# The last expert tile's second layer in a PSUM bank of its own, in a fused cross-attention and routed-FFN kernel

## The chip, the cores and the metric

The kernel runs on one core of one Trainium2 chip. The metric is the device time of one execution in microseconds (us). Engines are named as the profile names them: PE is TensorE (PEld its weight loads, PEldq the sequencer that feeds it), DVE is VectorE, ACT is ScalarE, POOL is GpSimd (POOLq its sequencer), SP is SyncE.

## What is computed

A gated cross-attention layer, then a gated feed-forward layer in which each token goes to one of eight experts. Cut to what matters here:

```python
x = x + tanh(g_xattn) * cross_attention(layernorm(x), ctx, ...)
# the routed feed-forward, 2048 tokens of width 256
n = layernorm(x)
expert_id = argmax(n @ wr + br)                 # one of 8
h = gelu(n @ w1[e] + b1[e])                     # 256 -> 1024, the first layer
y = h @ w2[e] + b2[e]                           # 1024 -> 256, the second layer
x = x + tanh(g_ffn) * y[the token's own expert]
```

## The kernel before

The tokens are sorted by expert into rows of a buffer in DRAM, and the routed layer then works through **NT = 23 tiles** of 128 rows, numbered 0 to 22, each with one expert. Five engines run the same software pipeline, written out by hand as `fbody(s, par)` for s = 0 to 27, where `par` is s % 2. In step s PE does the first layer of tile s-2 (L956) and the second layer of tile s-4 (L971), interleaved over eight chunks c of the hidden width; the transposes of a later tile (L924) come in between. So tile 20's second layer shares step 24 with the first layer of tile 22, the last one; tiles 21 and 22 have steps 25 and 26 to themselves, with 16 matmuls each (eight `wide` ones of 512 columns and eight `narrow` ones of 256).

Weights and hidden values are split in a high and a low fp16 part. Columns D to 2D of a second-layer bank hold the product of the high hidden part `hh` with the low weight part, columns 0 to D the rest. DVE adds the two halves into the row (L1277, which writes `rr`, and L1280, which writes `yo`); these two are called the evacuation of a tile below. POOL then scatters the 128 finished rows to the output with an indirect DMA (L602).

Semaphores set the order around the change. `f_y` counts the tiles whose second layer PE has finished, `f_yo` the tiles that DVE has evacuated, `f_last` the two halves of tile 22's `hl` (the low part of the hidden values; for this tile DVE makes `hh` and `hl` in halves, L1313 and L1315, with no part for POOL), `f_sc` the scatters that landed.

The eight banks of PSUM are `ps[0]` to `ps[7]`. In the routed layer banks 0 and 1 take the transposes of tile t in `ps[t % 2]` (read by ACT at L717 and DVE at L1287), banks 2 to 5 the first layer, and banks 6 and 7 the second layer, tile t in `ps[6 + t % 2]`. So a tile t writes the bank of tile t-2, and PE waits at L936 until `f_yo` says that tile t-2 is evacuated. DVE works in the order of its own program: in step 24 it makes `hh` and `hl` of tile 22, and only in step 25 does it evacuate tile 20, in step 26 tile 21, in step 27 tile 22. The functions that matter are `fbody` of PE (L928) and `fbody` of DVE (L1270).

Of the kernel before, what the change touches and what calls it, by code (L numbers as in the profile page):

```python
# [17 lines left out]
def gated_cross_attention_then_routed_ffn(nc, x, ctx_in, ind, g_attn, g_ffn, wq, wk, wv, wo,  # L18
                                          wr, br, w1, b1, w2, b2, out):
    B, NQ, D = x.shape  # L20
# [27 lines left out]
    NT = (NTOK + NE * (P - 1)) // P  # L48
# [20 lines left out]
    with ctx:  # L69
# [3 lines left out]
        def sem(name):  # L73
            return ctx.enter_context(nc.semaphore(name))
# [105 lines left out]
        def sbi(name, shape, dt):  # L180
            return inner.enter_context(nc.sbuf_tensor(name, shape, dt))
# [17 lines left out]
        hh = sbi("hh", [P, 2, FC, P], F16)  # L199
        hl = sbi("hl", [P, 2, FC, P], F16)  # L200
# [4 lines left out]
        ps = [ctx.enter_context(nc.psum_tensor(f"ps{i}", [P, 512], F32)) for i in range(8)]  # L205
# [96 lines left out]
        f_yo = sem("f_yo")  # L302
# [7 lines left out]
        def wait(eng, s, v):  # L310
            if not isinstance(v, int) or v > 0:
                eng.wait_ge(s, v)
# [31 lines left out]

        PAD_SPLIT = (3, 5)
        FIRST = 4

        def fhas(s, lag):
            return 0 <= s - lag < NT
# [387 lines left out]
        def _(pe):  # L737
            pe.wait_ge(consts, NCONSTS)
            for n, (kind, arg, who) in enumerate(fills):
# [3 lines left out]
                if kind == "ctxT":  # L743
                    pe.wait_ge(ld_ctx, 16)
                    for k in range(DK):
                        for b in range(B):
                            c = (k * B + b) * KEYS
# [169 lines left out]
            def part_of(e, at, n):  # L917
                return wflat[:, at:at + (NE - 1) * EXP + n][:, bass.ds(e * EXP, n)]

            def turned(t, k):  # L920
                if k == 0:
                    pe.wait_ge(f_xn, t + 1)
                    wait(pe, f_xl, t - 1)
                ins = pe.transpose(ps[t % 2][:, k * P:(k + 1) * P], xnf[:, t % 2, k * P:(k + 1) * P], ident[:, :])  # L924
                if k == DK - 1:
                    ins.then_inc(f_xt, 1)

            def fbody(s, par):  # L928
                if fhas(s, 0) and not fhas(s, 2):
                    for k in range(DK):  # L930
                        turned(s, k)
                if fhas(s, 4):
                    e_out = expert(s - 4)
                    if s < FPEEL:
                        pe.wait_ge(w_lo, 2 * e_out + 2)
                    wait(pe, f_yo, s - 4 - 1)  # L936
                if fhas(s, 2):
                    e_in = expert(s - 2)
                    if s < FPEEL:
                        pe.wait_ge(w_lo, 2 * e_in + 1)  # L940
                    if s - 2 >= COPIED:
                        pe.wait_ge(w_cp[par], 16 * ((s - COPIED) // 2))
                    pe.wait_ge(f_xl, s - 2 + 1)
                for c in range(FC):
                    half, low = c // (FC // 2), c % (FC // 2)
                    if fhas(s, 2):
                        t = s - 2
                        if low == 0:
                            wait(pe, f_ge, 2 * (t - 2) + half + 1)
                        dst = ps[2 + 2 * par + half][:, low * P:(low + 1) * P]  # L950
                        for k in range(DK):
                            at = k * F + c * P
                            high = w1c[:, par, at:at + P] if t >= COPIED else part_of(e_in, at, P)
                            low_part = part_of(e_in, WE + at, P)
                            for i, (w, r) in enumerate(((high, fxh), (high, fxl), (low_part, fxh))):
                                ins = pe.matmul(dst, w, r[:, par, k, :],  # L956
                                                start=(k == 0 and i == 0), stop=(k == DK - 1 and i == 2))
                        if low == FC // 2 - 1:
                            ins.then_inc(f_h, 1)
                    if fhas(s, 4):  # L960
                        t = s - 4
                        if t < NT - 1:
                            if c == 0:
                                pe.wait_ge(f_hl, t + 1)
                        elif low == 0:
                            pe.wait_ge(f_last, half + 1)
                        at = 2 * WE + c * 2 * D
                        wide = (ps[6 + par][:, :], hh[:, par, c, :], 2 * D)
                        narrow = (ps[6 + par][:, 0:D], hl[:, par, c, :], D)
                        for i, (dst, l, n) in enumerate((wide, narrow) if c < FC - 1 else (narrow, wide)):  # L970
                            ins = pe.matmul(dst, l, part_of(e_out, at, n), start=(c == 0 and i == 0),  # L971
                                            stop=(c == FC - 1 and i == 1))
                        if c == FC - 1:
                            ins.then_inc(f_y, 1)
                    if fhas(s, 0) and fhas(s, 2) and c in (6, 7):
                        turned(s, c - 6)
                if s == FPEEL - 1:
                    pe.wait_ge(w_lo, NP)
            fsteps(fbody)

        @block.vector
        def _(dve):
# [279 lines left out]
            def normal(t):  # L1263
                r = rr[:, t % RING, :]
                wait(dve, f_xt, t - 1)
                dve.wait_ge(ld_r[t % SEMS], 16 * (t // SEMS + 1))
                dve.tensor_scalar(xnf[:, t % 2, :], r[:, 0:D], r[:, D:D + 1], r[:, D + 1:D + 2],
                                  ALU.mult, ALU.add).then_inc(f_xn, 1)

            def fbody(s, par):  # L1270
                if fhas(s, 5):
                    t = s - 5
                    dve.wait_ge(f_pre, t + 1)
                    wait(dve, f_sc[t % OUTS], 16 * (t // OUTS))
                    dve.wait_ge(f_y, t + 1)
                    y = ps[6 + t % 2]
                    dve.scalar_tensor_tensor(rr[:, t % RING, 0:D], y[:, D:2 * D], gate_s[:, :],  # L1277
                                             rr[:, t % RING, 0:D], ALU.mult, ALU.add).then_inc(f_t1, 1)
                    dve.wait_ge(f_t1, t + 1)
                    dve.scalar_tensor_tensor(yo[:, t % OUTS, :], y[:, 0:D], gate_s[:, :],  # L1280
                                             rr[:, t % RING, 0:D], ALU.mult, ALU.add).then_inc(f_yo, 1)
                if s == 0:
                    normal(0)
                if fhas(s, 1):
                    t, r = s - 1, rr[:, (s - 1) % RING, :]
                    dve.wait_ge(f_xh, t + 1)
                    dve.tensor_tensor(fxl[:, 1 - par, :, :].rearrange("p k m -> p (k m)"), ps[1 - par][:, 0:D],  # L1287
                                      fxh[:, 1 - par, :, :].rearrange("p k m -> p (k m)"),
                                      ALU.subtract).then_inc(f_xl, 1)
                if s - 1 in AT_FSTEP:  # L1290
                    low_of_piece(AT_FSTEP[s - 1])
                if fhas(s, 1):
                    if t == 0:
                        dve.wait_ge(ld_b2, 16)
                    dve.wait_ge(f_xn, t + 1)
                    dve.scalar_tensor_tensor(r[:, 0:D],
                                             b2t[:, :, :].rearrange("p e d -> p (e d)")[:, bass.ds(expert(t) * D, D)],
                                             gates[:, 3:4], r[:, 0:D], ALU.mult, ALU.add).then_inc(f_pre, 1)
                    dve.tensor_copy(ids[:, t, :], r[:, D + 2:D + 3]).then_inc(f_id, 1)
                if s + 1 < NT:  # L1300
                    normal(s + 1)
                if 0 <= s - 2 < NT - 1:
                    t = s - 2
                    dve.wait_ge(f_ge, 2 * (t + 1))
                    wait(dve, f_y, t - 1)
                    dve.tensor_copy(hh[:, par, :, :], hid[:, par, :, :]).then_inc(f_hh, 1)  # L1306
                elif s - 2 == NT - 1:
                    t = s - 2
                    wait(dve, f_y, t - 1)
                    for half in range(2):  # L1310
                        c = slice(half * FC // 2, (half + 1) * FC // 2)
                        dve.wait_ge(f_ge, 2 * t + half + 1)
                        dve.tensor_copy(hh[:, par, c, :], hid[:, par, c, :]).then_inc(f_hh, 1)  # L1313
                        dve.wait_ge(f_hh, t + half + 1)
                        dve.tensor_tensor(hl[:, par, c, :], hid[:, par, c, :], hh[:, par, c, :],  # L1315
                                          ALU.subtract).then_inc(f_last, 1)
# [28 lines left out]
```

## Time and profile before

| | us |
|---|---|
| median of the runs (3: 350.77, 350.96, 351.61) | 350.96 |
| the profiled execution, its own time | 351.02 |
| span of the profiled execution, first to last instruction | 349.3 |
| mean granted TensorE clock of the execution, share of full | 0.991 |

The span is the stretch that the trace covers; 1.72 us of the execution's own time lie outside it. Moments such as 338.32 are microseconds from the start of the span. PE is busy in 93% of the span, and 8.10 us at the end (341.20 to 349.30) hold the last evacuation, the last scatter and the end of the program.

### The profile page before, as it was taken

What the parts mean: (1) busy time and instruction counts of PE and PEld (TensorE: products, weight loads), DVE (VectorE), ACT (ScalarE), POOL (GpSimd) and SP (SyncE); (2) the same over time, 40 slices, a digit from 0 to 9 for tenths busy, and PEclk for the clock granted to TensorE, in tenths of its full rate; (3) what the DMA queues carried; (4) which work ended last, traced back from release to release, by engine and by line L of the source; (5) the groups of instructions that cost most, each with busy time, mean ns of one, the idle gap of its engine ahead of it and who ended that gap; (6) DMA issues with size and microseconds to landing.
All of it is one profiled execution on the core that took longest, in us unless ns stands there. A gap on an engine that the chain in (4) does not pass through costs nothing.

```text
span 349.3 us, 9397 instructions
## 1 busy us (share of the span) xinstructions
PE 323.5 (93%) x2953; PEld 259.8 (74%) x2953; DVE 259.8 (74%) x726; ACT 217.9 (62%) x851; POOL 158.6 (45%) x142
## 2 busy tenths in 40 slices
PE   3999998889999999999999869999999999999990
PEld 3898765667778888887887757777778888888850
DVE  2699753798989999989986637899985756657451
ACT  1368478998979999999940128678644444444420
POOL 8153021333545444444443502457864646556451
PEclk9999999999999999999999989999999999999998
DMA  5950150313323341414154425656434343423200
GB/s 193 361 201 1 32 211 0 102 64 124 83 102 85 98 160 39 151 33 152 32 182 161 145 68 176 218 194 200 134 107 138 136 168 110 158 107 136 82 10 0
DMA packets 26387, 42.40 MB, mean 121 GB/s; under 512 B 2985, under 2 KB 20613, under 8 KB 26213
## 3 DMA queue, kind: packets, MB, share of 16 engines
q1 hardware_dynamic: 20805, 34.69, 29.4%
q0 software_dynamic: 2016, 4.63, 3.8%
q10 hardware_dynamic: 3520, 2.49, 2.5%
q8 instruction: 26, 0.43, 0.5%
q14 instruction: 20, 0.16, 0.2%
HBM read 29.56 MB, written 6.34 MB: 103 GB/s over the span
## 4 chain that ended last, share of the span: by engine, by line
PE 73%; ACT 9%; DVE 8%; issue 3%; POOL 2%; SPq 1%; DMA 1%; ACTq 0%; DVEq 0%; POOLq 0%
PE ps L956 19%; PE ps L971 17%; PE ps L827 11%; PE ps L858 9%; ACT WALL L675 6%; PE ps L818 4%; PE ps L797 2%; PE ps L760 2%; PE ps L809 2%; PE ps L924 2%; ACT WALL L397 2%; PE ps L780 1%; ACT pth L659 1%; DVE WALL L1017 1%; PE ps L839 1%
## 5 line engine op out<-in xcount | busy, mean ns | idle before, releaser
L675 ACT ACTIVATE WALL<-ps,nb 128x77 f32<-128x77 f32 x256 | 79.1, 363 | 13.6 <-DVE nb L1155 13.6
L727 ACT ACTIVATE hid<-ps,b1c 128x128 f32<-128x128 f32 x184 | 52.7, 369 | 54.8 <-PE ps L956 54.5
L956 PE MATMUL ps<-fxh,WALL 128*128 128x128 f16 x528 | 82.0, 223 | 0.4 <-issue 0.2
L595 POOL TENSOR_TENSOR hl<-hid,hh 128x1024 f16<-128x1024 f32 x22 | 46.7, 2125 | 58.7 <-DVE hh L1306 58.7
L971 PE MATMUL ps<-WALL,hh 128*128 x184 | 69.1, 380 | 0.8 <-DVE yo L1280 0.8
L574 POOL TENSOR_TENSOR WALL<-WALL,rz 128x1232 f32<-128x1232 f32 x16 | 36.0, 2249 | 68.3 <-DVE rz L1186 68.3
L675 ACT ACTIVATION_READ_ACCUMULATOR WALL<-ps,nb 128x1 f32 x256 | 62.4, 244 | 0.0
L956 PEld LDWEIGHTS ps<-fxh,WALL 128*128 x528 | 49.5, 99 | 10.5 <-issue 3.3
L971 PE MATMUL ps<-WALL,hl 128*128 x184 | 49.9, 273 | 0.0
L858 PE MATMUL ps<-WALL,xth 128*128 128x462 f16 (+1 forms) x192 | 48.5, 336 | 0.4 <-ACT WALL L675 0.4
L827 PE MATMUL ps<-vwh,pth 128*128 128x256 f16 x160 | 43.6, 273 | 0.1
L827 PE MATMUL ps<-vwh,ptl 128*128 128x256 f16 x160 | 43.6, 273 | 0.0
L827 PE MATMUL ps<-vwl,pth 128*128 128x256 f16 x160 | 43.6, 273 | 0.0
L404 DVE SCALAR_TENSOR_TENSOR WALL<-stage,WALL 128x1024 f16<-128x1024 f32 (+1 forms) x22 | 42.9, 1951 | 0.0
L956 PE MATMUL ps<-fxh,w1c 128*128 128x128 f16 x208 | 40.2, 219 | 0.0
L956 PE MATMUL ps<-fxl,w1c 128*128 128x128 f16 x208 | 40.2, 219 | 0.0
L1306 DVE CAST hh<-hid 128x1024 f16<-128x1024 f32 x22 | 15.2, 689 | 28.2 <-ACT hid L727 28.2
L602 POOL DMA_INDIRECT out_dram<-yo,ids x23 | 30.3, 1318 | 8.5 <-issue 5.4
L397 ACT ACTIVATE WALL<-stage 128x2048 f16<-128x2048 f32 (+1 forms) x20 | 32.8, 1641 | 1.8 <-DMA stage<-in_L_ffn_w_dram 1.8
L956 PE MATMUL ps<-fxl,WALL 128*128 128x128 f16 x160 | 32.7, 224 | 0.0
L858 PE MATMUL ps<-WALL,xtl 128*128 128x462 f16 (+1 forms) x96 | 32.3, 336 | 0.0
L1148 DVE TENSOR_REDUCE mx<-ps 128x6 f32<-128x462 f32 (+1 forms) x48 | 27.8, 580 | 1.4 <-PE ps L858 1.4
(149 smaller groups left out, 687.4 us busy)
## 6 DMA issues: line engine op xcount, KB each, us to landing
stage<-in_L_ffn_w_dram SPq DMA_DIRECT2D x16, 1024.0 KB, 5.5
w1c<-WALL SPq DMA_DIRECT2D x13, 512.0 KB, 3.0
rr<-rowbuf SPq DMA_DIRECT2D x23, 130.0 KB, 2.2
WALL<-in_x_dram SPq DMA_DIRECT2D x4, 512.0 KB, 10.9
xr<-in_x_dram ACTq DMA_DIRECT2D x16, 128.0 KB, 2.0
WALL<-in_L_xattn_Wq_dram SPq DMA_DIRECT2D x1, 1024.0 KB, 9.9
WALL<-in_L_xattn_Wv_dram SPq DMA_DIRECT2D x1, 1024.0 KB, 10.9
WALL<-in_L_xattn_Wo_dram SPq DMA_DIRECT2D x1, 1024.0 KB, 12.2
```

Of the source, the lines that this page charges most:

```text
L397: nc.scalar.activation(hi, src, ACT.Copy, scale=(SC_W1, SC_W2)[p % 2]).then_inc(w_hi, 2 // parts)
L404: ins = nc.vector.scalar_tensor_tensor(lo, src, (SC_W1, SC_W2)[p % 2], hi, ALU.mult, ALU.subtract)
L574: pool.tensor_tensor(pv, pv, rz[:, par, :].unsqueeze(2).to_broadcast([P, H, KEYS]), ALU.mult).then_inc(s_nm, 1)
L595: pool.tensor_tensor(hl[:, par, :, :], hid[:, par, :, :], hh[:, par, :, :], ALU.subtract).then_inc(f_hl, 1)
L602: pool.indirect_dma_start(outf[:, :], bass.IndirectOffsetOnAxis(ids[:, t, :], 0), yo[:, t % OUTS, :], None, bounds_check=NTOK - 1, oob_is_ ...
L675: ins = act.activation(probs[:, par, h * KEYS:(h + 1) * KEYS], S[g][:, (h - h0) * KEYS:(h - h0 + 1) * KEYS], ACT.Exp, bias=nb[:, h:h + 1], ...
L727: ins = act.activation(hid[:, par, cc, :], ps[2 + 2 * par + g][:, c * P:(c + 1) * P], ACT.Gelu, bias=b1c[:, bass.ds(e * FC + cc, 1)], scal ...
L827: ins = pe.matmul(bank[:, 0:D], l[:, t % 2, c, :], r[:, t % 2, c, :], start=(c == 0 and i == 0), stop=(c == KC - 1 and i == 2))
L858: ins = pe.matmul(S[g][:, 0:nh * KEYS], l[:, k, xs], r[:, par, k, cols], start=(k == 0 and i == 0), stop=(k == DK - 1 and i == 2))
L956: ins = pe.matmul(dst, w, r[:, par, k, :], start=(k == 0 and i == 0), stop=(k == DK - 1 and i == 2))
L971: ins = pe.matmul(dst, l, part_of(e_out, at, n), start=(c == 0 and i == 0), stop=(c == FC - 1 and i == 1))
L1148: dve.tensor_reduce(mx[:, h0:h0 + nh], S[g][:, 0:nh * KEYS].rearrange("p (h k) -> p h k", k=KEYS), X_AXIS, ALU.max).then_inc(s_mx, 1)
```

## The change

A helper `y_bank` names the bank of a tile's second layer. For tiles 0 to 21 it is the one of before; for tile 22 it is `ps[22 % 2]`, that is bank 0, which the transposes of the even tiles have used until then. PE no longer waits on `f_yo` ahead of tile 22, and DVE evacuates tile 22 from bank 0.

```diff
+        def y_bank(t):
+            return ps[6 + t % 2] if t < NT - 1 else ps[t % 2]
+
...
                     e_out = expert(s - 4)
                     if s < FPEEL:
                         pe.wait_ge(w_lo, 2 * e_out + 2)
-                    wait(pe, f_yo, s - 4 - 1)
+                    if s - 4 < NT - 1:
+                        wait(pe, f_yo, s - 4 - 1)
...
                         at = 2 * WE + c * 2 * D
-                        wide = (ps[6 + par][:, :], hh[:, par, c, :], 2 * D)
-                        narrow = (ps[6 + par][:, 0:D], hl[:, par, c, :], D)
+                        y = y_bank(t)
+                        wide = (y[:, :], hh[:, par, c, :], 2 * D)
+                        narrow = (y[:, 0:D], hl[:, par, c, :], D)
...
                     dve.wait_ge(f_y, t + 1)
-                    y = ps[6 + t % 2]
+                    y = y_bank(t)
                     dve.scalar_tensor_tensor(rr[:, t % RING, 0:D], y[:, D:2 * D], gate_s[:, :],
```

```order
L971 MATMUL ps7<-WALL,hl 128x256
L971 MATMUL ps7<-WALL,hh 128x512
L971 ISA [waits f_last,f_yo]
L971 MATMUL ps6<-WALL,hh 128x512
L971 MATMUL ps6<-WALL,hl 128x256
```

and now stands, under line numbers that are five higher:

```order
L976 MATMUL ps7<-WALL,hl 128x256
L976 MATMUL ps7<-WALL,hh 128x512
L976 ISA [waits f_last]
L976 MATMUL ps0<-WALL,hh 128x512
L976 MATMUL ps0<-WALL,hl 128x256
```

The wait on `f_yo` is gone from the first instruction of tile 22, the one on `f_last` stays, and all 16 matmuls of the tile write bank 0.

## Rows read from the trace of the kernel before

**Rows 1.** The page: span, chain's shares, a group (busy, mean ns | idle before, releaser).
```profile
span 349.3 us, 9397 instructions
...
PE 73%; ACT 9%; DVE 8%; issue 3%; POOL 2%; SPq 1%; DMA 1%; ACTq 0%; DVEq 0%; POOLq 0%
...
L971 PE MATMUL ps<-WALL,hh 128*128 x184 | 69.1, 380 | 0.8 <-DVE yo L1280 0.8
```

**Rows 2.** The chain that ended last, from 336 on: start us, us, what.
```profile
337.18 0.49 DVE rr L1277
...
337.70 0.50 DVE yo L1280
338.19 0.13 issue
338.32 2.79 PE ps L971 x16
...
342.34 0.03 POOLq L602
```

**Rows 3.** Timeline of PE: start us, us, instructions, idle before and its releaser.
```profile
334.56 0.59 PE L971 MATMUL ps<-WALL,hh 128*128 x2
...
337.16 0.38 PE L971 MATMUL ps<-WALL,hh 128*128 x1
338.32 0.39 PE L971 MATMUL ps<-WALL,hh 128*128 x1 [0.78 <-DVE yo L1280]
```

**Rows 4.** Windows: length, busy us (instructions) of PE, PEld, DVE, ACT, POOL; PEclk, DMA, GB/s.
```profile
334.78:337.38 2.60, 2.60 (x17) 1.47 (x15) 2.33 (x5) 1.11 (x4) 0.97 (x1) 1.00 0.10 32
337.38:338.32 0.94, 0.16 (x1) 0.01 (x1) 0.90 (x3) 0.00 (x0) 0.00 (x0) 1.00 0.00 0
338.32:340.93 2.61, 2.61 (x16) 1.48 (x16) 0.74 (x2) 0.00 (x0) 1.58 (x2) 1.00 0.01 0
```

**Rows 5.** Timeline of DVE from 335 on: tile 22's halves and the evacuations.
```profile
335.51 0.69 DVE L1315 TENSOR_TENSOR hl<-hid,hh 128x512 f16<-128x512 f32 x1
...
336.57 0.69 DVE L1315 TENSOR_TENSOR hl<-hid,hh 128x512 f16<-128x512 f32 x1
...
338.61 0.48 DVE L1280 SCALAR_TENSOR_TENSOR yo<-ps,gate_s,rr 128x256 f32<-128x256 f32 x1
341.23 0.48 DVE L1277 SCALAR_TENSOR_TENSOR rr<-ps,gate_s,rr 128x256 f32<-128x256 f32 x1 [2.14 <-PE ps L971]
341.75 0.48 DVE L1280 SCALAR_TENSOR_TENSOR yo<-ps,gate_s,rr 128x256 f32<-128x256 f32 x1
```

**Rows 6.** Sequencer instructions by line: count, ns min/median/max, first and last start.
```profile
L966 PEldq EVENT_SEMAPHORE  x1: 51/51/51, 336.2 to 336.2; - x1
...
L971 PEldq FUSED_REGOPS  x184: 46/46/46, 216.9 to 339.1; - x184
...
L601 POOLq EVENT_SEMAPHORE  x1: 2526/2526/2526, 339.7 to 339.7; - x1
...
L69 POOLq DRAIN  x1: 3503/3503/3503, 345.5 to 345.5; - x1
```

**Rows 7.** Timeline of POOL from 335 on: scatters of tiles 19, 21 and 22.
```profile
335.02 0.97 POOL L602 DMA_INDIRECT out_dram<-yo,ids  x1 [0.30 <-issue]
...
340.32 0.97 POOL L602 DMA_INDIRECT out_dram<-yo,ids  x1 [0.30 <-issue]
343.10 0.97 POOL L602 DMA_INDIRECT out_dram<-yo,ids  x1 [1.80 <-issue]
```

**Rows 8.** An early scatter beside DVE's L404 (timelines), and such scatters by line.
```profile
232.06 3.20 DVE L404 SCALAR_TENSOR_TENSOR WALL<-stage,WALL 128x2048 f16<-128x2048 f32 x1
...
233.26 2.89 POOL L602 DMA_INDIRECT out_dram<-yo,ids  x1 [0.15 <-issue]
...
L602 POOL DMA_INDIRECT out_dram<-yo,ids x3: 2861/2864/2892, 233.3 to 245.2; - x3
```

**Rows 9.** Timeline of DVE from 326 on: the last reader of bank 0.
```profile
326.78 0.41 DVE L1287 TENSOR_TENSOR fxl<-ps,fxh 128x256 f16<-128x256 f32 x1
```

## The prediction, made before the changed kernel ran

> **What bounds the kernel now.** The page comes first. The span is 349.3 us, and 73% of the chain that ended last is PE [rows 1]. The change touches one border near the end only, so the rest of the reading is of the last 15 us.
>
> There the chain of waits is read in order of time [rows 2]. It does not run along PE. At 337.18 it lies on DVE, which evacuates tile 20 (L1277, then L1280 at 337.70). It goes over to PE at 338.32 after 0.13 us of handing over, takes the 16 matmuls of tile 22, goes back to DVE at 341.23 for tile 22's evacuation, and to POOL, whose sequencer is released at 342.34 and whose scatter starts at 343.10 [rows 2, 5, 7]. In the timeline of PE the last matmul of tile 21 starts at 337.16 and the first of tile 22 at 338.32, with 0.78 us of idle that DVE's `yo` at L1280 ended [rows 3]. The page's row for all 184 such matmuls has 0.8 us of idle in all, put down to the same line [rows 1], so this is the only border at which PE waits for a second-layer bank.
>
> Why does PE wait there and not at the other borders? In step 24 DVE does the two halves of tile 22's `hh` and `hl` first (L1315 at 335.51 and 336.57, each 0.69 us [rows 5]), and tile 20's evacuation queues behind them. That one ends at 338.19, and bank 6, which tile 22 is to write, is free only then.
>
> **How large the gap is.** Wide matmuls that follow each other start 0.21 us apart: two of them, one the last of tile 20 and one the first of tile 21, together span 0.59 us where one takes 0.38 [rows 3]. That row is also the model for the border in question, since tile 21 follows tile 20 with no idle at all. After the wide matmul at 337.16 the next could start at 337.16 + 0.21 = 337.37, or 337.38 if the windows' rounding is followed, where tile 21 takes 2.60 us and tile 22, after the gap, 2.61 us [rows 4]. Tile 22 began at 338.32. The gap is 338.32 - 337.38 = **0.94 us** [rows 4].
>
> **The change, part by part.**
>
> *The wait on `f_yo` ahead of tile 22 goes.* Nothing else on PE stands behind it, as tile 22 is PE's last work. What is late next is one of three things. The first is `f_last`, the wait that stays: its first half was there at 336.2, when PE's sequencer passed L966 [rows 6], 1.2 us ahead of 337.38. Its second half comes with the end of L1315 at 336.57 + 0.69 = 337.26 [rows 5], and PE needs it after four chunks, half of 2.61 us, so at 337.38 + 1.30 = 338.68 [rows 4]. That is 1.42 us early. If PE needed both halves at once it would still be 0.12 us early. The second is the sequencer, which must have the first matmul ready. It set its last weight address at 339.1 while the last chunk's matmuls ended near 341.1 [rows 2, 6], so it runs well over a microsecond ahead. It passed L966 at 336.2, before tile 21 was through. The third is PE itself, free at 337.38. It is the last of the three, so tile 22 starts then. I bound the cost of a fresh start by 0 (the border of tiles 20 and 21 [rows 3]) and 0.13 us (the handing over at 338.19 [rows 2]); I take 0, because the border is the nearer row: the same instructions, with no wait open.
>
> *Bank 0 in place of bank 6.* Its last reader, L1287 of tile 22, starts at 326.78 and takes 0.41 us [rows 9], ten microseconds ahead. The 16 matmuls are of the same sizes. DVE now evacuates tile 20 from bank 6 while PE writes bank 0, instead of standing with PE idle. It did the same before with tile 21's evacuation, whose L1280 at 338.61 ran beside tile 22's matmuls and took 0.48 us, as did the one at 341.75 with PE idle [rows 5]. So I cost this at 0.
>
> *DVE.* Order and work are the same. Tile 21's evacuation ends at 338.61 + 0.48 = 339.09 [rows 5] as before. PE then ends tile 22 0.94 us earlier, so L1277 of tile 22 moves from 341.23 to 340.29 and its L1280 ends at 341.75 + 0.48 - 0.94 = 341.29. DVE is idle from 339.09 to 340.29, so it is still PE that it waits for.
>
> *POOL.* The sequencer took up the wait for tile 22's rows at 339.7 and stood in it for 2.53 us, and the scatter started 343.10 - 342.34 = 0.76 us after the release [rows 2, 6, 7]. With the release at 341.40 the scatter can start at 342.16. Tile 21's scatter, which now has tile 22's evacuation beside it, stands ahead of it: it runs from 340.32 to 341.29, and the next could follow 0.30 us later, at 341.59 [rows 7]. 341.59 is ahead of 342.16 by 0.57 us, so POOL is not the bound.
>
> *Behind the scatter.* The transfer, POOL's drain (3.50 us, from 345.5) and the last barrier [rows 6] follow it in a fixed order. I let them move with it.
>
> **The sum.** The gain is 0.94 us, with nothing given back. The profiled execution took 351.02 us in all, its span and 1.72 us around it; 351.02 - 0.94 = 350.08. It lay 0.06 us above the median of the runs, 350.96, so the median forecast is **350.0 us**, 0.27% less than before.
>
> **A rule weighed against the rows.** The one new overlap that could cost something is tile 22's evacuation on DVE beside tile 21's scatter on POOL. Early in the routed layer three scatters beside DVE's L404 took 2.86 to 2.89 us, against 0.97 us at the end [rows 7, 8]. The first of them ended at 236.15, that is 0.89 us after the L404 that had started at 232.06 [rows 8], as if it had waited for DVE to finish. But the scatter at 335.02 took 0.97 us though L1315, which reads `hid` and `hh`, ran from 335.51 [rows 5, 7].
> The Trainium skill says (SBUF — State Buffer, "Who interferes with whom") that a DVE instruction with two SBUF inputs contends with a GpSimd instruction that reads SBUF, and one with at most one SBUF input, outside the two-port modes, does not. By that rule L1277 and L1280, which take one input from PSUM, leave the scatter alone, and the sum stays 0.94 us. The long scatters beside L404 agree with it, the one beside L1315 does not show the contention that it names.
>
> **The rivals.**
>
> *The scatter waits for DVE.* If tile 21's scatter waited for L1277 and L1280 of tile 22 as the early ones did for L404, it would end 0.89 us after 341.29, at 342.18, and tile 22's would start 0.30 us later, at 342.48 instead of 342.16. The gain would be 0.94 - 0.32 = 0.62 us: 350.3 us. The row at 335.02 speaks against it [rows 7].
>
> *No gain.* The change would not do what it says if the end were not tied to tile 22's scatter, say because POOL's drain of 3.50 us ended at a moment of its own [rows 6]. Then all 0.94 us would turn into waiting at the end: 351.0 us. Against it speaks that the drain starts after the scatter's landing, in order on its queue.
>
> *Slower.* If the price of the new overlap is the whole long scatter, whatever the length of the DVE work, tile 21's takes 2.89 us [rows 8] in place of 0.97, from 340.32 to 343.21, and tile 22's starts at 343.51, 0.41 us later than before: 351.4 us. It decides from a scatter of 2.48 us on (340.32 + 2.48 + 0.30 = 343.10); below that there is still a gain. The same row at 335.02 speaks against it, and that the long ones all had a DVE instruction of 3.20 us beside them [rows 8], where the evacuation has two of 0.48 us.
>
> **How the numbers follow.** Chances: the forecast 0.80, the scatter that waits 0.08, no gain 0.06, slower 0.06. The runs before lay from 0.19 us below their median to 0.65 above it, so the forecast alone reaches from 349.8 to 350.7 us. With the fresh start of 0.13 us and the first rival it reaches 350.9, short of no gain and slower, which is 0.12 left out; to the low side I allow 0.4 us, twice the spread of the runs: **349.6 to 350.9**.
>
> About 0.3%, 1.05 us, is what a measurement of this kernel can tell from no change. The forecast gain of 0.94 us lies just inside it, 0.11 us from the border, which is less than the spread of the runs. So I give a good third of the forecast's 0.80 to faster by over 0.3%, with a little for a larger step: 0.32. Within 0.3% is 0.65, with both small-gain rivals and nearly all of slower, whose 0.41 us is 0.12%. Slower by over 0.3% is 0.03.
>
> **What would show it.** In the profile after, PE's timeline should have no idle between the last matmul of tile 21 and the first of tile 22, which should start near 337.4 if the earlier part is unchanged. Tile 20's evacuation should end at the same distance from tile 22's `hl` as before, about 0.9 us after PE went on. Tile 22's evacuation should follow its last matmul, tile 22's scatter should start about 0.87 us after `yo`, and tile 21's should still take 0.97 us. From the scatter's start to the end of the span it should be 6.2 us, as now (349.3 - 343.10). The prediction is wrong if a gap stays on PE with another releaser, if tile 21's scatter grows, or if the last stretch grows by what the border loses.

## The result, and the profile after

| | before | after |
|---|---|---|
| median of 9 runs each, us | 351.46 | 350.45 |
| their lowest and highest, us | 350.56, 351.78 | 349.87, 351.08 |
| the profiled execution, its own time, us | 351.02 | 350.50 |
| span of the profiled execution, us | 349.3 | 348.7 |

The ratio estimated from all these runs is 0.9975, with a 95% interval of 0.9964 to 0.9987: the kernel is 0.25% faster, some 0.9 us, and clear of no change by a little. The two medians alone would give 0.9971, that is 1.01 us, which lies within the interval. By the bound of 0.3% that the prediction set it counts as the same.

The page after, its span and the row of the second layer's wide matmuls (busy us, mean ns of one, then idle before):

```profile
span 348.7 us, 9396 instructions
...
L976 PE MATMUL ps<-WALL,hh 128*128 x184 | 69.0, 380 | 0.0
```

The 0.8 us of idle that this row had in [rows 1] are gone from all 184 matmuls. The chain of waits at the end (start us, us, what) no longer passes over DVE between tiles 21 and 22:

```profile
335.05 5.54 PE ps L976 x34
...
340.71 0.49 DVE rr L1282
...
341.23 0.49 DVE yo L1285
...
341.82 0.03 POOLq L605
...
342.58 0.97 POOL out_dram L605
```

In [rows 2] PE had 2.79 us of the end, behind two DVE instructions and a handing over. Now one stretch of 5.54 us holds both tiles. The timeline of PE shows the two borders and the last matmul:

```profile
335.00 0.59 PE L976 MATMUL ps<-WALL,hh 128*128 x2
...
337.60 0.59 PE L976 MATMUL ps<-WALL,hh 128*128 x2
...
340.19 0.38 PE L976 MATMUL ps<-WALL,hh 128*128 x1
```

The row at 337.60 is the border of tiles 21 and 22, and it reads as the one at 335.00 does, that of tiles 20 and 21: two wide matmuls in 0.59 us, no idle. Windows of one tile each (length, then busy us and count of PE, PEld, DVE, ACT, POOL, then granted clock) say the same:

```profile
335.21:337.81 2.60, 2.60 (x17) 1.57 (x16) 2.33 (x5) 1.12 (x4) 0.98 (x1) 1.00 0.10 32
337.81:340.41 2.60, 2.60 (x17) 1.47 (x15) 1.64 (x4) 0.00 (x0) 0.93 (x1) 1.00 0.00 0
```

The window of 0.94 us that lay between them in [rows 4] has no counterpart. On DVE and POOL (timelines) the rest of the chain is:

```profile
339.04 0.48 DVE L1285 SCALAR_TENSOR_TENSOR yo<-ps,gate_s,rr 128x256 f32<-128x256 f32 x1
340.71 0.48 DVE L1282 SCALAR_TENSOR_TENSOR rr<-ps,gate_s,rr 128x256 f32<-128x256 f32 x1 [1.19 <-PE ps L976]
```

```profile
340.75 0.97 POOL L605 DMA_INDIRECT out_dram<-yo,ids  x1 [0.30 <-issue]
342.58 0.97 POOL L605 DMA_INDIRECT out_dram<-yo,ids  x1 [0.85 <-issue]
```

DVE's idle ahead of tile 22's evacuation fell from 2.14 us [rows 5] to 1.19 us, POOL's ahead of the last scatter from 1.80 [rows 7] to 0.85: 0.95 us each, the gap that PE lost.

**A yardstick that leaves out the earlier part.** The span fell by 0.6 us only, since the routed layer itself began later in this execution. DVE's first `xnf`, on the chain of both, of before and then of after:

```profile
205.99 0.42 DVE xnf L1267
```

```profile
206.44 0.42 DVE xnf L1272
```

These 0.45 us arise ahead of the change, in work that it does not touch. So below I measure from the start of tile 20's last wide matmul to the start of the last scatter. Before, that is 343.10 - 334.56 = 8.54 us [rows 3, 7], after 342.58 - 335.00 = 7.58 us: **0.96 us less**. Each such figure comes from the one profiled execution of a kernel.

### The profile page after: what moved, and what is told of

Same layout as the page of the kernel before. It is cut to its first block, busy times and chain, and to the rows that moved or that the text cites. A ratio compares the mean times of both kernels' runs of the same rounds, so it can differ in the third digit from the quotient of the medians.

```text
span 348.7 us, 9396 instructions
## 1 busy us (share of the span) xinstructions
PE 323.1 (93%) x2953; PEld 258.4 (74%) x2953; DVE 259.8 (74%) x726; ACT 218.0 (62%) x851; POOL 158.7 (45%) x142
## 3 DMA queue, kind: packets, MB, share of 16 engines
q10 hardware_dynamic: 3520, 2.49, 2.6%
## 4 chain that ended last, share of the span: by engine, by line
PE 70%; ACT 9%; DVE 8%; DMA 5%; issue 2%; SPq 2%; POOL 2%; ACTq 0%; DVEq 0%; POOLq 0%
PE ps L960 19%; PE ps L976 17%; PE ps L830 11%; PE ps L861 9%; ACT WALL L678 6%; PE ps L821 4%; DMA WALL<-in_x_dram 3%; PE ps L800 2%; PE ps L812 2%; DVE bst L1048 2%; ACT WALL L400 2%; PE ps L927 1%; ACT pth L662 1%; DVE WALL L1022 1%; PE ps L842 1%
```

## Experiments

Two explanations were open. Mine: PE waited because tile 20's evacuation stood behind tile 22's halves in DVE's order, and the bank matters only as it takes the wait away. The rival: the other bank itself makes PE faster. A second question was what limits the end once the gap is closed.

### The bank without the wait's removal

```diff
                     e_out = expert(s - 4)
...
-                    if s - 4 < NT - 1:
-                        wait(pe, f_yo, s - 4 - 1)
+                    wait(pe, f_yo, s - 4 - 1)
```

(against the changed kernel)

> Tile 22 goes into bank 0 as in the changed kernel, but PE keeps the wait until tile 20 is evacuated. If the gain is the wait's, PE has its gap of 0.9 us at the border to tile 22 again, released by yo of tile 20, and the time is that of the kernel before (ratio 1.000). If the other bank itself brings the gain, there is no gap and the ratio stays near 0.9975.

Measured: ratio to before 1.0003 (0.9993 to 1.0013), and 343.26 - 334.73 = 8.53 us on the yardstick. In PE's timeline the gap is back, with the releaser it had:

```profile
334.73 0.59 PE L975 MATMUL ps<-WALL,hh 128*128 x2
...
337.33 0.38 PE L975 MATMUL ps<-WALL,hh 128*128 x1
338.49 0.39 PE L975 MATMUL ps<-WALL,hh 128*128 x1 [0.78 <-DVE yo L1284]
```

So bank 0 alone brings nothing, to within some 0.1%; the rival falls. All of the gain is the wait's.

### The same gain without a new bank

```diff
             def fbody(s, par):
-                if fhas(s, 5):
+                if fhas(s, 5) and s - 5 != NT - 3:
+                    evacuated(s - 5)
...
                 elif s - 2 == NT - 1:
                     t = s - 2
+                    evacuated(t - 2)
                     wait(dve, f_y, t - 1)
```

(against the kernel before; `evacuated(t)` holds the waits, L1277 and L1280 as they were)

> Banks and waits as before; DVE evacuates tile 20 ahead of tile 22's two halves of hh and hl instead of behind them. If the gap comes from DVE's order, bank 6 is free at about 336.0 and the gap goes without a new bank: the halves come 1.0 us later (about 337.2 and 338.3), PE needs them at 337.38 and 338.68, so PE goes on without idle or with up to 0.1 us, and the ratio is near 0.9975. If the halves become the new wait, the gap stays with hl as its releaser, and the ratio is between 0.999 and 1.000.

Measured: ratio 0.9978 (0.9967 to 0.9989), and 342.89 - 335.29 = 7.60 us on the yardstick. DVE's timeline, then PE's:

```profile
336.32 0.48 DVE L1278 SCALAR_TENSOR_TENSOR yo<-ps,gate_s,rr 128x256 f32<-128x256 f32 x1
...
337.17 0.69 DVE L1318 TENSOR_TENSOR hl<-hid,hh 128x512 f16<-128x512 f32 x1
...
338.24 0.69 DVE L1318 TENSOR_TENSOR hl<-hid,hh 128x512 f16<-128x512 f32 x1
```

```profile
337.89 0.61 PE L971 MATMUL ps<-WALL,hh 128*128 x2
```

This end runs 0.73 us later than in the kernel before (335.29 against 334.56), so moments are compared within it. Tile 20 is out of bank 6 at 336.80, the first half of `hl` is there at 337.86, and PE crosses the border in 0.61 us in place of 0.59. It was close: the half ended a quarter of a microsecond before tile 22's first matmul, at 338.12. With the same banks as before the gap is closed, so PE waited because the halves stood ahead of tile 20's evacuation on DVE.

### How long DVE may take

Four subtractions on DVE whose results are not used, ahead of tile 20's evacuation, in the kernel before; then one and four of them in the changed kernel.

```diff
                         dve.tensor_tensor(hl[:, par, c, :], hid[:, par, c, :], hh[:, par, c, :],
                                           ALU.subtract).then_inc(f_last, 1)
+                    for i in range(4):
+                        dve.tensor_tensor(stage[:, 0, i * 512:(i + 1) * 512].rearrange("p (c m) -> p c m", m=P),
+                                          hid[:, par, c, :], hh[:, par, c, :], ALU.subtract)
```

**Four in the kernel before.**

> The kernel before, with four idle subtractions on DVE (0.61 us apart, 2.4 us in all) between tile 22's last half and tile 20's evacuation; their results are not used. If the evacuation sets when PE goes on, all of it lands on the end: the gap on PE grows from 0.9 to 3.4 us, and the time by 2.4 us (ratio 1.007). If PE waited for something else, the gap would grow by less.

Measured: ratio 1.0089 (1.0067 to 1.0110), more than 1.007, and 347.22 - 334.60 = 12.62 us on the yardstick, 4.08 more than before. PE's timeline and the windows on both sides of the gap:

```profile
337.20 0.38 PE L971 MATMUL ps<-WALL,hh 128*128 x1
340.77 0.48 PE L971 MATMUL ps<-WALL,hh 128*128 x1 [3.19 <-DVE yo L1280]
...
341.26 0.63 PE L971 MATMUL ps<-WALL,hh 128*128 x1
...
344.84 0.38 PE L971 MATMUL ps<-WALL,hh 128*128 x1
```

```profile
334.82:337.42 2.60, 2.60 (x17) 1.47 (x15) 2.33 (x5) 1.11 (x4) 0.97 (x1) 1.00 0.10 32
337.42:340.77 3.35, 0.16 (x2) 0.01 (x1) 3.31 (x7) 0.00 (x0) 0.00 (x0) 1.00 0.00 0
340.77:344.40 3.63, 3.63 (x12) 1.76 (x13) 0.73 (x2) 0.00 (x0) 1.94 (x2) 0.53 0.01 0
```

The gap grew from 0.94 to 3.35 us, by 2.41 us, as my explanation says. But the 1.67 us on top were not foreseen: tile 22 took 4.28 us (340.77 to 344.84 + 0.21) in place of 2.61, most of its wide matmuls 0.63 us in place of 0.38, at a granted clock of 0.53. The fall shows once PE works again, as the first of them still took 0.48 us, and it is over before the tile's end, as the last took 0.38. The six runs lay between 353.55 and 355.60 us, wider than those of any other kernel here, and their median lies 3.34 us above the kernel before: less than the 4.08 us of the profiled execution. Perhaps not every execution paid the whole 1.67 us; only one has a trace.

**One in the changed kernel.**

> The changed kernel with one such subtraction (0.6 us). Tile 21's evacuation then ends 0.6 us later, but DVE had 1.2 us of idle before tile 22's, so nothing at the end moves: no gap on PE, tile 22's evacuation right behind its last matmul, ratio to before 0.9975 as without it. If DVE had no slack left, the time would rise by 0.6 us, to a ratio of 0.999.

Measured: ratio 0.9967 (0.9954 to 0.9980), 342.79 - 335.15 = 7.64 us on the yardstick, against 7.58. PE's border has no gap, and 0.61 us of delay cost 0.06 us. These come from POOL (timeline):

```profile
341.51 0.97 POOL L605 DMA_INDIRECT out_dram<-yo,ids  x1 [0.30 <-issue]
342.79 0.97 POOL L605 DMA_INDIRECT out_dram<-yo,ids  x1 [0.30 <-issue]
```

Tile 22's scatter now starts 0.30 us after the end of tile 21's, which was delayed by the subtraction. That is the 0.57 us of slack that the prediction gave POOL, used up.

**Four in the changed kernel.**

> The changed kernel with four such subtractions (2.4 us). Of these 1.2 us fill DVE's idle, and 1.2 us land on tile 22's evacuation and the end: no gap on PE, ratio to before 1.001 (351.7 us). The difference to the kernel before with the same four is 0.94 + 1.2, so 2.1 us. If the bank did not take PE off the evacuation, this difference would be 0.9 us or less.

Measured: ratio 1.0026 (1.0016 to 1.0037), more than 1.001, and 344.25 - 334.81 = 9.44 us on the yardstick, 1.86 more than the changed kernel. DVE's timeline and the end of the chain:

```profile
341.66 0.48 DVE L1282 SCALAR_TENSOR_TENSOR rr<-ps,gate_s,rr 128x256 f32<-128x256 f32 x1
342.17 0.48 DVE L1285 SCALAR_TENSOR_TENSOR yo<-ps,gate_s,rr 128x256 f32<-128x256 f32 x1
```

```profile
342.98 0.98 POOL out_dram L605
343.95 0.30 issue
344.25 0.97 POOL out_dram L605
```

PE again has no gap and its last matmul starts at 340.01, so tile 22's evacuation could have started 0.52 us later, as after, at 340.53; it started at 341.66. That is 1.13 us past DVE's slack, close to the 1.2 expected. The rest is POOL: the scatter could have started 0.87 us after `yo` ended at 342.65, at 343.52, but three scatters stood in a row at 1.27 us each, which put it at 344.25, 0.73 us later. 1.13 + 0.73 = 1.86. My expectation left POOL out, whose slack is smaller than DVE's. Against the kernel before with the same four subtractions the difference of the medians is 354.76 - 352.27 = 2.49 us, above the 2.1 us expected and far from the 0.9 us or less that would have spoken against the explanation. On the yardstick it is 12.62 - 9.44 = 3.18 us, as that kernel paid for the slower clock too and this one for POOL's queue.

### Was it the idle that slowed PE?

```diff
+                    if s - 4 == NT - 1:
+                        keep_warm(28)
                     wait(pe, f_yo, s - 4 - 1)
```

(against the kernel before with the four subtractions; `keep_warm` issues matmuls of `ones` into bank 1 that nobody reads)

> The kernel before with four idle subtractions on DVE ahead of tile 20's evacuation (as in the run that stretched the gap), and 28 matmuls on PE whose results are not used, 256 columns each and about 3.0 us in all, in the gap of 3.35 us. In that run tile 22 took 4.3 us in place of 2.6, at a granted clock of 0.53. If it was the idle of PE that brought the clock down, tile 22 takes 2.6 us at 1.00 again and the time is the gap's own growth, 2.4 us: ratio to before 1.007. If the four subtractions or the evacuation slow PE down, tile 22 stays at 4.3 us and the ratio is 1.009 or more.

Measured: ratio 1.0071 (1.0057 to 1.0084), with runs from 353.50 to 354.03 us. PE's timeline, and a window over tile 22:

```profile
337.45 3.22 PE L844 MATMUL ps<-ones 128*128 128x256 bf16 x28
340.80 0.39 PE L973 MATMUL ps<-WALL,hh 128*128 x1
...
341.13 0.38 PE L973 MATMUL ps<-WALL,hh 128*128 x1
```

```profile
340.00:343.50 3.50, 3.37 (x23) 1.84 (x20) 1.50 (x4) 0.00 (x0) 1.67 (x2) 1.00 0.01 0
```

With the gap filled the clock stays at 1.00, a wide matmul takes 0.38 us again, and tile 22 lasts from 340.80 to 343.19 + 0.21, 2.60 us. DVE's work and the moment at which PE goes on are the same in both kernels (340.77, 340.80). The last scatter says what that is worth:

```profile
345.58 0.97 POOL L602 DMA_INDIRECT out_dram<-yo,ids  x1 [1.80 <-issue]
```

With tile 20's last wide matmul at 334.64 the yardstick is 10.94 us, 1.68 less than without the fillers and 2.40 more than before, which is the gap's own growth. So in the profiled execution without fillers it was PE's idle that brought the clock down, and not the subtractions or the evacuation, and this is a price on top of the wait. The runs say the same less sharply: the median lies 2.35 us above the kernel before in place of 3.34, and the intervals of the two ratios overlap.

### A shorter end

```diff
+                        if t == NT - 1:
+                            one = y[:, 0:D]
+                            parts = [(at, one, hh[:, par, c, :], D), (at, one, hl[:, par, c, :], D),
+                                     (at + D, one, hh[:, par, c, :], D)]
...
+                    if t < NT - 1:
+                        dve.scalar_tensor_tensor(rr[:, t % RING, 0:D], y[:, D:2 * D], gate_s[:, :],
+                                                 rr[:, t % RING, 0:D], ALU.mult, ALU.add).then_inc(f_t1, 1)
...
```

(against the changed kernel; for tile 22 alone each chunk is three matmuls of 256 columns into the same 256, and DVE's L1282 is left out)

> The changed kernel, and for tile 22 alone the two halves of the sum are added in PSUM: per chunk three matmuls of 256 columns into the same 256 columns in place of one of 512 and one of 256, so DVE's evacuation of this tile is one instruction in place of two. If the end is now the chain of tile 22's matmuls, evacuation and scatter, it falls by one DVE step, 0.5 us, with PE's tile as long as before (2.6 us): ratio to before 0.996. If the third weight load per chunk slows PE, its tile gets longer by up to 0.8 us (8 loads of 0.1 us) and the gain is eaten: 0.9975 to 0.998.

Measured: ratio 0.9952 (0.9939 to 0.9965), and 342.52 - 335.43 = 7.09 us on the yardstick, 0.49 less than the changed kernel. DVE's timeline, then POOL's:

```profile
341.17 0.48 DVE L1291 SCALAR_TENSOR_TENSOR yo<-ps,gate_s,rr 128x256 f32<-128x256 f32 x1 [1.22 <-PE ps L981]
```

```profile
341.18 0.97 POOL L605 DMA_INDIRECT out_dram<-yo,ids  x1 [0.30 <-issue]
342.52 0.97 POOL L605 DMA_INDIRECT out_dram<-yo,ids  x1 [0.37 <-issue]
```

DVE has one step left for this tile. PE's 24 matmuls of 256 columns run at the pace of the 16: from one chunk's `hl` matmul to the next 0.33 us, the last at 340.76. This version is faster than both kernels, and POOL, whose idle ahead of the last scatter fell to 0.37 us where 0.30 is the least seen between two scatters in a row, is about to become the bound.

## Why the prediction was right, and where a moment missed

- **The size of the gap, 0.94 us.** The yardstick fell by 0.96 us, and the medians by 1.0 us at a ratio of 0.9975 where 0.9973 was forecast. The median of 350.45 us lies within 349.6 to 350.9. It lies 0.45 us above the 350.0 forecast; the kernel before, run more often, had a median of 351.46 in place of 350.96, 0.50 us higher, which is about the same shift.
- **Why this border and not the others.** The prediction's answer, that tile 20's evacuation queues behind tile 22's halves, is half of it: DVE has the same order for every tile. One step earlier it makes `hh` of tile 21 and then evacuates tile 19 (timeline before):

```profile
330.65 0.69 DVE L1306 CAST hh<-hid 128x1024 f16<-128x1024 f32 x1 [2.13 <-ACT hid L727]
331.26 0.48 DVE L1277 SCALAR_TENSOR_TENSOR rr<-ps,gate_s,rr 128x256 f32<-128x256 f32 x1
331.77 0.48 DVE L1280 SCALAR_TENSOR_TENSOR yo<-ps,gate_s,rr 128x256 f32<-128x256 f32 x1
```

Bank 7 was free at 332.25, 2.53 us before PE wanted it at 334.78. Two things differ for tile 22. Its halves hold DVE for 2.20 us (334.98 to 337.18) where `hh` alone held it for 0.61. And PE's step is 2.60 us where it was 5.28, as the last wide matmuls of tiles 19, 20 and 21 start at 329.28, 334.56 and 337.16. An estimate from these rows, which no run tried apart: with 0.61 us ahead of it, tile 20's evacuation would have ended at 334.98 + 0.61 + 1.01 = 336.60, and with a step of 5.28 us PE would have wanted bank 6 at 340.06; either alone would have left no gap.
- **What is late next on PE: PE itself.** Right; the border takes 0.59 us as its model did, a fresh start costs 0. In the run with DVE's order changed, `hl` comes a quarter of a microsecond ahead of need and costs 0.02.
- **Bank 0 costs and brings nothing.** Right, by the run with the bank alone: 1.0003.
- **DVE's idle of 1.2 us and POOL's margin of 0.57 us.** DVE's was 1.19. POOL's was 340.75 + 0.97 + 0.30 = 342.02 against 342.58, so 0.56. The delayed kernels show both being used up.
- **The scatter beside DVE.** Tile 21's scatter at 340.75 had tile 22's L1282 and L1285 beside it and took 0.97 us. Neither the rival that it waits nor the slower one came true. The time alone could not have told: the median of 350.45 us is nearer to the first rival's 350.3 than to 350.0, and it is the trace that decides. By the rule of the Trainium skill (SBUF — State Buffer, "Who interferes with whom") on DVE instructions with one SBUF input, no contention was due, and the trace agrees with its 0.97 us: of tensors, these two read only `rr` from SBUF.
- **The end moves with the scatter.** POOL's drain took as long as in [rows 6] and began 0.5 us earlier, as the scatter did, and from the scatter's start to the end of the span it is 6.1 us where 6.2 were expected; the no-gain rival falls. Sequencer instructions by line (ns, then start):

```profile
L69 PEldq DRAIN  x1: 2348/2348/2348, 338.3 to 338.3; - x1
...
L69 POOLq DRAIN  x1: 3503/3503/3503, 345.0 to 345.0; - x1
```

The first row bears on PE's sequencer: it had issued everything by 338.3, two microseconds before the last matmul.

- **What missed:** the moment. Tile 22 started at 337.81, not near 337.4, and the profiled execution took 350.50 us, not 350.08. The condition that the prediction set, an unchanged earlier part, did not hold: the routed layer began 0.45 us later in that execution. It has no part in the step at the end.
- **Smaller slips in the working.** Tile 20's evacuation ended 0.80 us after PE went on (338.13 + 0.48 - 337.81), not about 0.9; the rows of before give 0.81 too. The range's upper end is not the sum of its parts: 350.0 + 0.65 + 0.13 + 0.32 is 351.1, not 350.9, and the measured median lies below both. The long scatters beside L404 were four, not three; the fourth, at 251.14, took 2.86 us as well. And 0.3% was too wide a bound for what can be told from no change, since nine runs of each kernel told 0.25%.

Two expectations of the experiments failed where the prediction had not looked: the clock after a longer idle, and POOL's slack once DVE's is gone.

## What to carry to other kernels

A buffer that is free "two tiles later" is free only when the engine that empties it gets to that. At the end of this pipeline the emptying engine kept its order, but had more work ahead of the emptying, and the engine that wanted the buffer came back for it in half the time. Look at which instruction ended the wait, then at what stood ahead of it in its own queue: here either the queue's order or another buffer closed the gap, for the same gain. When a gain is smaller than the spread of the executions, measure it in the trace from a fixed event just before the change to the last event that depends on it.

## What the runs showed of the hardware that was not expected

A gap of 0.94 us on PE, 0.78 of it idle, left the granted clock at 1.00 [rows 3, 4]. One of 3.35 us, 3.19 of it idle, was followed by 3.63 us at 0.53, on average near the lower of the two levels, 1.2 GHz in place of 2.4 (see above), and tile 22 then took 1.67 us longer. Filling the gap with matmuls that nobody reads kept it at 1.00. So in the profiled execution the wait cost half as much again in slower matmuls, and by the medians of the two kernels some 1.0 us (3.34 against 2.35).

A second, smaller thing was seen and not tested. Where DVE's order was changed, tile 20's scatter took 1.04 us in place of 0.97:

```profile
337.67 1.04 POOL L602 DMA_INDIRECT out_dram<-yo,ids  x1 [0.96 <-DVE yo L1278]
```

It ran beside the end of `hl` at 337.17, the second half's cast to fp16 and the start of `hl` at 338.24. Which of the three it met, or whether it met any, was not tried.
